# Two phases of a gated decoder: the normalised rows scaled on ScalarE, a block's sums ahead of the rest of the block before, four rooms for the experts' results

**Profiler page.** How to read it: one execution, slowest core, us unless ns; L and a number is a source line. 1 busy time by engine, 2 the same in 40 slices (tenths; PEclk the granted TensorE clock), 3 DMA queues, 4 the chain that set the end, 5 groups by cost and what they waited for, 6 DMA issues and landing times. The chain is left out here.

```text
span 1646.6 us, 29379 instructions
## 1 busy us (share of the span) xinstructions
PE 1420.2 (86%) x9785; PEld 1139.1 (69%) x9786; DVE 696.3 (42%) x1884; ACT 640.7 (39%) x1437; POOL 484.9 (29%) x548
## 2 busy tenths in 40 slices
PE   4999987999999999699997899946568898777598
PEld 3467765799999986467775799934355677645487
DVE  3455543400000006267752400047842564649575
ACT  2344543144444432145653244421133444323352
POOL 2455551022222210223321022215307534221330
PEclk9999997999999999879998999977879999988799
DMA  5800004556566643000003656620035875010000
GB/s 166 262 1 2 2 2 155 164 174 198 196 205 201 193 142 112 0 1 2 1 1 95 206 179 205 205 66 0 0 128 163 268 220 182 20 52 1 1 25 26
DMA packets 111835, 173.72 MB, mean 106 GB/s; under 512 B 20315, under 2 KB 88557, under 8 KB 111225
## 3 DMA queue, kind: packets, MB, share of 16 engines
q1 hardware_dynamic: 101567, 144.26, 28.0%
q0 software_dynamic: 10176, 28.24, 4.8%
HBM read 133.06 MB, written 39.35 MB: 105 GB/s over the span
## 5 line engine op out<-in xcount | busy, mean ns | idle before, releaser
L715 DVE TENSOR_REDUCE nmax<-ps 128x2 f32<-128x512 f32 (+1 forms) x256 | 145.9, 618 | 122.0 <-PE ps L893 73.5
L1392 ACT ACTIVATE kT<-ps,b_sb 128x128 f32<-128x128 f32 x312 | 114.7, 368 | 155.7 <-PE ps L1501 134.6
L675 ACT ACTIVATE wbuf<-ps 128x512 f32<-128x512 f32 (+1 forms) x256 | 123.9, 542 | 91.9 <-PE ps L916 91.3
L1501 PEld LDWEIGHTS ps<-qT,wbuf 128*128 128x128 f32 x1248 | 145.4, 192 | 3.9 <-issue 1.9
L1501 PE MATMUL ps<-qT,wbuf 128*128 128x128 f32 x1248 | 145.7, 275 | 1.7 <-issue 1.7
L1511 PE MATMUL ps<-L0f_second,kT 128*128 x624 | 141.1, 379 | 0.0
L271 POOL TENSOR_TENSOR sm<-sm,mhalf 128x4 f32<-128x4 f32 (+1 forms) x40 | 43.8, 1094 | 313.1 <-DVE sm L266 313.1
L1511 PEld LDWEIGHTS ps<-L0f_second,kT 128*128 128x128 f32 x624 | 115.5, 190 | 14.1
L335 ACT ACTIVATE xnT<-ps 128x512 f32<-128x512 f32 (+1 forms) x64 | 37.1, 596 | 198.9 <-PE ps L312 96.5
L916 PE MATMUL ps<-nmT_r,sel_r 32*128 32x256 f32 (+1 forms) x512 | 109.6, 426 | 0.0
L1903 ACT ACTIVATE kT<-ps,b_sb 128x128 f32<-128x128 f32 x152 | 55.5, 368 | 72.8 <-PE ps L1984 62.8
(11 more groups left out here) (442 smaller groups left out, 3115.3 us busy)
## 6 DMA issues: line engine op xcount, KB each, us to landing
wbuf<-in_L_w SPq DMA_DIRECT2D x66, 1024.0 KB, 5.2
tree_rows<-rt SPq DMA_DIRECT2D x3, 3151.0 KB, 27.4
prob<-tree_rows SPq DMA_DIRECT2D x69, 137.0 KB, 3.5
tree_outputs<-probT SPq DMA_DIRECT2D x69, 128.0 KB, 3.0
L0f_second<-in_L_w SPq DMA_DIRECT2D x8, 1024.0 KB, 11.9
ts<-in_L_b SPq DMA_DIRECT2D x58, 128.0 KB, 3.0
wbuf<-in_L_rec SPq DMA_DIRECT2D x3, 2048.0 KB, 10.8
expert_rows<-vbuf SPq DMA_DIRECT2D x2, 2048.0 KB, 11.2
```

Source lines behind the costliest of these rows:

```text
L675: act.activation(PT[:, k, :, q0:], ps[:, a_bank("ST", b, k), :].rearrange("p (h s) -> p h s", h=2)[:, :, q0:], ACT.Exp, scale=scale).then_ ...
L715: ins = dve.tensor_reduce(nmax[:, b % 2, qt, h:h + 2], bank[:, :, 0:keys(qt)], AXX, ALU.max, negate=True)
L1392: act.activation(hs[:, f, :], hidden(f), func, bias=b1_sb[:, v, f:f + 1]).then_inc(h_in, 1)
L1501: ins = pe.matmul(hidden(f), first[v][:, kk, f * P:(f + 1) * P], xgT[:, kk, :], start=(kk == 0), stop=(kk == KD - 1))
```

**Starting point.**

| | us |
|---|---|
| median of 3 runs (1647.24 to 1649.98) | 1648.39 |
| the profiled execution's own time | 1648.31 |
| its span in the profile | 1646.6 |
| last expert's output copied (L1777) to last turned store of the experts phase (L335) | 1083.90 to 1120.08 |
| linear attention, first matmul to last store | 1121.07 to 1196.23 |
| first instruction of the trees phase on TensorE | 1197.04 |

**Computes.**

```python
x = x + jnp.tanh(g_ffn[1]) * _L1_ffn_ref(_layernorm(x), ...)      # experts; the kernel's phase_resident
x = x + jnp.tanh(g_xattn[2]) * _L2_xattn_ref(_layernorm(x), ctx, ctx, mask, ...)   # phase_linear
# inside _L2_xattn_ref, q being the normalised x:
score = jnp.einsum('bhqd,bhkd->bhqk', Q, K) / dk
ctx = jnp.einsum('bhqk,bhkd->bhqd', jnp.where(mask, -jnp.inf, score), V)
y = q + linear(ctx, wo_w, wo_b)
return ln_g * (y - mu) * rsqrt(var + eps) + ln_b
x = x + jnp.tanh(g_ffn[2]) * _L2_ffn_ref(_layernorm(x), ...)      # trees; the phase behind
```

**Change tried.**

- `Norm` can start at a place `at` of larger tables (`stats` 16 wide, `sm` 10 x 16), so that norms run beside each other without sharing rooms, and it can be `on_act`: VectorE works out minus the mean as an eighth tiny instruction, POOL multiplies it with the power in a second one, and **ScalarE** does the four 128x256 instructions of the result (`result_on_act`, scale and bias by row). The matrix `gatew` of the first phase moves into `kT`, which makes the room.
- End of the experts: four rooms for the results, two in `prob` and two in `probT`; all four loads are issued at once. VectorE only combines and takes statistics, a block behind the other, with two norms in turn; ScalarE scales block b+1 before it stores the turned rows of block b.
- Linear attention: the loops are written out. VectorE takes `outputs` (with the post norm's sums) of block b+1 ahead of `residual` (L283, L289 and the next norm's sums) of block b. There are four `kv` rooms, two each of `ts4` and `xs4`, two post norms and two next norms. POOL does the heads and rows of blocks 0 and 1 at the start, and those of block b+2 behind the power of post norm b and of next norm b-1. TensorE and ScalarE turn block b-2 behind block b, and the last two at the end.

```diff
+            def result_on_act(self, act, blk, j, outs, tiles):
+                act.wait_ge(self.rstd, 2 * (blk * self.per + j) + 2)
+                for t in range(self.w):
+                    ins = act.activation(outs(t), tiles(t), ACT.Identity, bias=self.part(9, t), scale=self.part(7, t))
+                ins.then_inc(self.link, 1)
 # Norm.moments
+                if self.on_act:
+                    dve.tensor_scalar(sm[:, 8, q], sm[:, 0, q], -0.5, None, ALU.mult)
 # Norm.power
+                if self.on_act:
+                    pool.wait_ge(self.rstd, 2 * (blk * self.per + j) + 1)
+                    pool.tensor_tensor(sm[:, 9, self.q], sm[:, 8, self.q], sm[:, 7, self.q], ALU.mult).then_inc(self.rstd, 1)
...
 # phase_resident
-            gat = [prob[:, :, :, :, :].rearrange("p a b c s -> p (a b c) s"), probT[:, :, :, :].rearrange("p a b s -> p (a b) s")]
+            gat = [x[:, i * 4:i * 4 + 4, :] for x in values for i in range(2)]
 # VectorE, combine(blk)
+                        dve.wait_ge(got[blk], 16)
...
+                        if blk >= 2:
+                            dve.wait_ge(nrm[blk % 2].link, nrm[blk % 2].done(blk // 2 - 1, 0))
+                        nrm[blk % 2].statistics(dve, blk // 2, 0, lambda t: x_tok[:, blk * 4 + t, :])
 # SyncE, load_result
-                        wait(sp, added, n_ch * max(0, blk - 1))
+                        sp.dma_start(gat[blk], rows.rearrange("(t p) d -> p t d", p=P)).then_inc(got[blk], 16)
 # ScalarE
+                    result(0)
                     for blk in range(NB):
+                        if blk + 1 < NB:
+                            result(blk + 1)
                         norm_T(blk)
...
 # phase_linear, POOL
+                    own_heads(0)
+                    pool.wait_ge(scaled, 1)
+                    add_rows(0)
+                    own_heads(1)
+                    add_rows(1)
+                    for blk in range(NB):
+                        post[blk % 2].power(pool, blk // 2, 0)
+                        if blk:
+                            nrm[(blk - 1) % 2].power(pool, (blk - 1) // 2, 0)
+                        if blk + 2 < NB:
+                            own_heads(blk + 2)
+                            add_rows(blk + 2)
+                    nrm[(NB - 1) % 2].power(pool, (NB - 1) // 2, 0)
 # ScalarE: behind q and c of blk
+                        if blk >= 2:
+                            turned(blk - 2)       # result_on_act, then the two stores
+                    turned(NB - 2)
+                    turned(NB - 1)
 # VectorE
+                    outputs(0)
+                    for blk in range(NB):
+                        if blk + 1 < NB:
+                            outputs(blk + 1)
+                        residual(blk)
 # TensorE: behind q, c and o of blk
+                        if blk >= 2:
+                            turn(blk - 2)
+                    turn(NB - 2)
+                    turn(NB - 1)
```

More of the change, by code:

```diff
@@ L1604, in phase_resident @@
             ld_g = [psem(n + f"ld_g{v}") for v in range(2)]
-            got = [psem(n + f"got{v}") for v in range(2)]
+            got = [psem(n + f"got{blk}") for blk in range(NB)]
             added = psem(n + "added")
-            nrm = Norm(n + "norm", 1, 4)
+            nrm = [Norm(n + f"norm{i}", 1, 4, 4 * i, on_act=True) for i in range(2)]
             t_full = psem(n + "t_full")
@@ L2037, in phase_linear @@
             wq, wo = attw[:, 0, 0], attw[:, 0, 3]
-            kv = probT[:, 0]
+            kv = [probT[:, blk] for blk in range(NB)]
             kv_in = psem(n + "kv_in")
@@ L2141, in _, with residual @@
-                        nrm.result(dve, blk, 0, lambda t: xs4[:, t, :], xp)
+                        post[blk % 2].statistics(dve, blk // 2, 0, lambda t: ts[:, t, :])
+                    def residual(blk):
+                        own, nxt = post[blk % 2], nrm[blk % 2]
+                        dve.wait_ge(pre, blk * 2 + 2)
+                        own.add_scaled(dve, blk // 2, 0, lambda t: ts4[blk % 2][:, t, :], rowsA[:, 3, :], x_of(blk))
+                        dve.wait_ge(own.link, own.done(blk // 2, 0))
+                        if blk >= 2:
+                            dve.wait_ge(nxt.link, nxt.done(blk // 2 - 1, 0))
+                        nxt.statistics(dve, blk // 2, 0, x_of(blk))
@@ L2143, in _, with turn @@
+                    outputs(0)
+                    for blk in range(NB):
+                        if blk + 1 < NB:
+                            outputs(blk + 1)
+                        residual(blk)
                 @block.tensor
                 def _(pe):
-                    def norm_T(blk):
-                        pe.wait_ge(nrm.link, nrm.done(blk, 0))
+                    def turn(blk):
+                        pe.wait_ge(nrm[blk % 2].link, nrm[blk % 2].done(blk // 2, 0))
                         for u in range(2):
-                            transpose_pair(pe, 7 - u, xs4[:, 2 * u:2 * u + 2, :]).then_inc(n_full, 1)
@@ L2150, in body @@
-                    def body(blk, first):
+                            wait(pe, xT_in, (blk - 1) * 2 + u + 1)
+                            transpose_pair(pe, 7 - u, xs4[blk % 2][:, 2 * u:2 * u + 2, :]).then_inc(n_full, 1)
+                    pe.wait_ge(ld_att[0], 32)
+                    for blk in range(NB):
                         for m in range(KD):
                             for k in range(KD):
-                                ins = pe.matmul(ps[:, m, :], wq[:, k, m * P:(m + 1) * P], xnT[:, k, ds(blk * BLK, BLK)],
+                                ins = pe.matmul(ps[:, m, :], wq[:, k, m * P:(m + 1) * P], xnT[:, k, blk * BLK:(blk + 1) * BLK],
@@ L2170, in body @@
                             ins.then_inc(o_full, 1)
-                        if not first:
-                            norm_T(blk - 1)
-                    pe.wait_ge(ld_att[0], 32)
-                    blocks(pe, body, norm_T)
+                        if blk >= 2:
+                            turn(blk - 2)
+                    turn(NB - 2)
+                    turn(NB - 1)
         class Single:
```

132 lines of the change are left out of this document (55 added, 77 removed).

**Effect.** The kernel now needs 0.79% less time.

| | before | after |
|---|---|---|
| median of 6 runs, us | 1648.09 | 1636.34 |
| lowest and highest | 1647.15 to 1662.87 | 1633.0 to 1641.42 |
| profiled execution, its own time | 1648.31 | 1633.0 |
| its span | 1646.6 | 1631.3 |

After to before is 0.9921, 95% interval [0.9899, 0.9943]: 9.4 to 16.6 us saved, against the 12.3 of the prediction.

A forecast was written before the change was run, and what follows sets the result against it. VectorE was taken to bound the end of the experts, and its scaling, held up behind GpSimd's long instructions, to keep TensorE waiting in linear attention. 1648.31 - 5.5 - 6.8 = 1636.0 us, range 1630 to 1642.

The forecast's parts named there:

- VectorE sets the end of the experts: End of the experts: VectorE's chain bounds it; 4.18 us a block after the change where it was 6.6, 5.5 us saved.
- ScalarE's scalings: Norm results scaled on ScalarE: 0.47 us each, four of them 1.9, bounds 1.5 and 2.0; 1.38 on VectorE.
- GpSimd's second instruction: The 128x4 product behind the norm's power: 0.2 us and 0.1 of handing over, bounds 0.1 and 1.1.
- The four loads: End of the experts: third and fourth land near 1094 and 1095.5, needed at 1099.4 and 1103.6, so no cost.
- Rival 4: End of the experts: the four loads share the engines, up to +4.3 us, 1640.3; chance 0.06.
- The power beside VectorE: Norms in both stretches: GpSimd's power delays no VectorE instruction; by the Trainium skill's rule the sum would be 1643.
- Rival 1: Both stretches: the power blocks VectorE for its whole length, +6.9 us, 1643; chance 0.05.
- Linear attention: Linear attention: last store at 68.4 us from the first matmul, where it was 75.2; 6.8 us saved.
- the stall is hidden: Linear attention: VectorE's moments lose 4.2 us behind GpSimd's run for block 3, hidden behind TensorE, so no cost.
- rival 2: Linear attention: q(3) runs at the low clock, +2.4 us on the path, 1638.4; chance 0.15.
- Rival 3: Linear attention: clock full from the first q, everything from o(0) on 2.4 us earlier, 1633.6; chance 0.12.
- Rival 5: Linear attention: TensorE stays at 1.2 GHz through blocks 1 to 3, some 8 us a block, three give 1660; chance 0.02.

The follow-up runs named there:

- e6: The changed kernel with two more 128x1024 additions on GpSimd behind the power of post norm 3; linear attention 72.11 us against 68.14, total 1639.66 (one run).
- e5: The changed kernel without GpSimd's two bias additions of block 3 in linear attention; that stretch 68.11 us against 68.14, total 1637.96 (one run).
- e9: The changed kernel with q(3) ahead of turn(0), last blocks scaled on VectorE, heads of block 3 earlier; linear attention 62.17 us, median 1636.39.
- e10: The changed kernel with VectorE doing the scaling at the end of the experts, one block late; that stretch 29.76 us against 27.85, median 1637.56.
- e12: The changed kernel with VectorE's blocks whole, q(3) first, last blocks scaled on VectorE, all heads first, no bias rows of blocks 2 and 3; linear attention 55.69 us.
- e4: The changed kernel with VectorE taking outputs and residual of each block together, as before; linear attention 67.00 us against 68.14, median 1634.58.
- e1: Only the end of the experts changed, linear attention as before; the stretches 28.03 and 74.86 us against 34.03 and 75.16, median 1645.0.
- e3: The changed kernel run again, unedited; linear attention 69.12 us against 68.14, median 1640.27, profiled execution 1653.59 against 1633.0.

**Why the prediction was right.**

- **VectorE sets the end of the experts.** Forecast: combines 4.18 apart; measured 4.05, which is 1.67 + 2.38. The added tiny instruction (0.08) hid in the wait behind it, the lower bound that the text gave, and the gap of 0.05 was counted twice, since the 2.38 already began at the end of L2129. Load to last store fell by 6.2 us, forecast 5.5; part of it is the first load landing 0.17 sooner. The last store ended 22.96 us after the first combine, forecast 23.5.
- **ScalarE's scalings** took 2.07 for four, forecast 1.9 between 1.5 and 2.0: just outside the bound, 0.52 each where the dearest row at hand had 0.498. Of the sum's terms this one was mis-sized, by 0.17 three times on the path.
- **GpSimd's second instruction** took 0.20, 0.26 to 0.31 beside VectorE; forecast 0.2 and 0.1.
- **The four loads** came in time: from issue to landing the first two took 4.9 us in the median and the last two 6.3, the first combine began 3.86 us after the first issue (4.03 before), and no later combine waits for its load. Rival 4 is out.
- **The power beside VectorE.** Forecast: it delays nobody. In after it takes 1.17 to 1.21 us, and the four L1801 beside it 1.67 as ever. Rival 1 is out. The Trainium skill (SBUF — State Buffer, section SBUF: two separate sides) has the shared port pair locked for the whole of an instruction; by e6 that holds for the 128x1024 additions (5.71 instead of 1.67), and the rows of this power do not show it.
- **Linear attention** went by the forecast's own clock: the first L297 at 25.14 after the first matmul (25.7), TensorE idle 2.87 ahead of turn(0) (3.1), the second outputs of block 3 done at 48.04 (48.03), the last store at 68.14 (68.4). The moments of block 2 lost 3.9 (4.2), in two held instructions where the forecast named one. That the stall is hidden, e5 shows. That it would cost its length without the cover, e6 shows in a like place.
- **Where it was off and it cancelled.** q(3) was forecast at full speed. It took 4.71 instead of 3.60, at a mean clock of 0.76: rival 2 in part, +1.1 of its +2.4. Against it stand 0.6 at the first L297, and with it at turn(0) (half of it from a q0 of 5.72 instead of 6.04), 0.3 from there to q(3) (1.51 instead of 1.77, a shorter turn), and 0.2 from the start of o(3) to its second outputs (3.74 instead of 3.96). That these sum to 0.0 is luck. Behind them VectorE's way to the last store was 0.25 shorter, though the scaling in it was 0.17 longer.
- **Rival 3** (clock full from the first q) did not come in after but did in e9, e10 and e12, three of 14 profiles. It is worth about the 2.4 that were said: against after q0 is 2.0 shorter, and of e10's L it took 2.15 (68.14 - 65.99). The cause of the difference between executions stays open.
- **Rival 5** (TensorE slow through three blocks) appeared in no profile.
- **What neither forecast nor rivals held.** The order "outputs ahead of residual" is part of the change and was counted as if the gain were its own. e4 shows that it costs 2 us. The gain of linear attention therefore lies in the other edits: the scaling on ScalarE, the rooms, and the turn two blocks late. The table on VectorE says where it arises, in scalings that VectorE no longer does and that stalled there. How much each edit gives stays open; no kernel took one of them alone.
- **The range.** The low prices that the text lists (-1.2, -0.3, -0.6) lead to 1633.9 and not to 1633.5, and the high ones to 1639.3; nothing hangs on it.

The total of 1636.0 against 1636.34 is closer than the method deserves. The stretches gave 13.2 us where 12.3 were forecast, and the medians 11.8, with several us of noise in every total. The profile of before, from which both the forecast and the 13.2 are counted, had its q of block 3 at a clock of 0.64: against e1's linear attention the two stretches would have given some 12.

**What to carry to other kernels.**

Price the change in the stretch that it touches, cut at events that every version has: here a part worth 2 us was plain in the stretch, and invisible in totals that spread over 10 or more. When an engine is held up by another one's long instruction, ask first what the held engine waits for next: the same stall of 4 us was free ahead of a wait for TensorE and paid in full where VectorE was alone. And when a change has an order as one of its parts, run it without the order.

**What the runs showed of the hardware.**

- The granted clock differs between executions of one kernel in the same place: over about the same 250 matmuls of the first attention phase it was 0.93 in after and 0.76 in e3, where they took 50 and 63 us. By the end of the experts 16 us lie between the two.
- The clock can be full in the first q right after a stretch at 0.52 (e10), and can be 0.63 there (after), with much the same work ahead.
- A held-up VectorE gets through more than one tiny instruction at a gap between two GpSimd instructions. At the gap near 1148.65 L258 ended and L259 passed in 0.15; I had counted on one at each gap.
- ScalarE needs 0.52 us for a 128x256 scaling from SBUF to SBUF with scale and bias by row (2.07 for four), where VectorE needs 0.35 (1.38 for four).
